# First attention's three loads of y issued in the fifth turn of the patch stage instead of at its end

## The diff under test

The wait for the first four y stores and the three loads move from behind the loop over turns into turn 5 of it, behind the load of the next patches and ahead of the wait for that turn's y. Nothing else is changed.

```diff
                     if 2 < i + 1 < GROUPS:
                         load_patches(i + 1)
+                    if i == 5:
+                        sp.wait_ge(y_stored, 64)
+                        for j in range(XRING):
+                            sp.dma_start(w["part_xs"][:, j, :, :].bitcast(F32), y_dram[j]).then_inc(w["tok_x_loaded"][j], 16)
                     sp.wait_ge(y_ready, 2 * i)
                     for a in range(2):
                         sp.dma_start(y_dram[2 * (i - 1) + a], yT[:, :, span(a, PART)].bitcast(F32)).then_inc(y_stored, 16)
 
-                sp.wait_ge(y_stored, 64)
-                for j in range(XRING):
-                    sp.dma_start(w["part_xs"][:, j, :, :].bitcast(F32), y_dram[j]).then_inc(w["tok_x_loaded"][j], 16)
                 sp.wait_ge(x1_stored, 16 * GROUPS)
```

## What the kernel has to compute

```python
x = jnp.einsum('bchpwq,dcpq->bhwd', xp, patch_w) + patch_b
x = _layernorm(x.reshape(B, -1, D), ln_g, ln_b)
x = x + _sinusoidal_pe(N, D)
def sparse_attn(y):
    qkv = (y @ qkv_w + qkv_b).reshape(B, nW, WIN, 3, NH, dh)
    ...
identity = x
x = ff(x)                 # y: end of the patch stage
x = sparse_attn(x)        # first attention ("tok")
x = x + identity
```

## The kernel as it stood

| what | value |
|---|---|
| time, median of 3 runs | 1146.31 us (1144.5 to 1147.77) |
| time of the profiled execution | 1136.36 us |
| its span | 1134.6 us |
| TensorE matmul busy | 1080.3 us, 95% of the span |
| VectorE, ScalarE, GpSimd busy | 66%, 52%, 44% |
| one `patch_raw` load: 1536 KB, issue to landing | 8.0 us |
| one `part_xs` load of y: 384 KB, issue to landing | 2.8 to 5.0 us |
| first matmul of the first attention: TensorE idle before it | 4.99 us, ended by the load of `part_xs` |

### Its profile

One profiled execution on the slowest core, in us unless ns is written; L12 is line 12 of the kernel. 1 busy time (PEld: TensorE's weight loads), 2 busy tenths in 40 slices (PEclk: granted clock), 3 DMA queues, 4 the chain that ended last, 5 costly groups with the idle time before them and its releaser, 6 DMA issues. The chain is left out here.

```text
span 1134.6 us, 28217 instructions
## 1 busy us (share of the span) xinstructions
PE 1080.3 (95%) x10569; PEld 910.2 (80%) x10569; DVE 746.7 (66%) x1589; ACT 591.3 (52%) x1070; POOL 498.1 (44%) x703
## 2 busy tenths in 40 slices
PE   8999999899998999998999988987999989999997
PEld 8988898578886888876777776665888878999987
DVE  4767676388885787755777765862888854445533
ACT  0333334278874555645777755753787843332331
POOL 3466646277775321116766641311777741111110
PEclk9999999999999999999999989999999999999999
DMA  8742231223231110100000004761233312222321
GB/s 281 182 150 98 97 139 42 84 71 114 86 99 44 43 55 28 55 29 1 3 3 2 3 3 126 237 226 30 86 101 102 86 44 65 78 58 57 80 63 43
DMA packets 101197, 90.57 MB, mean 80 GB/s; under 512 B 20439, under 2 KB 94746, under 8 KB 100060
## 3 DMA queue, kind: packets, MB, share of 16 engines
q1 hardware_dynamic: 101084, 89.03, 26.3%
HBM read 54.27 MB, written 34.74 MB: 78 GB/s over the span
## 5 line engine op out<-in xcount | busy, mean ns | idle before, releaser
L538 POOL TENSOR_TENSOR patch_hT_low<-patch_hT,patch_hT_high 128x512 fp32r<-128x512 f32 x48 | 65.6, 1387 | 12.8 <-DVE patch_hT_high L587 12.5
L224 PE MATMUL last_ps_f<-weights_fc,last_hT 128*128 128x192 f32 x384 | 67.0, 328 | 0.8 <-ACT last_hT L1995 0.8
L224 PE MATMUL patch_ps_patch<-front_patch_w,patch_raw 128*128 128x192 f32 x384 | 65.1, 326 | 2.0 <-DMA patch_raw<-in_patches 1.9
L224 PEld LDWEIGHTS patch_ps_patch<-front_patch_w,patch_raw 128*128 128x128 f32 x384 | 62.5, 190 | 2.9 <-issue 2.1
L224 PEld LDWEIGHTS last_ps_f<-weights_fc,last_hT 128*128 128x128 f32 x384 | 62.2, 190 | 2.6 <-ACT last_hT L1995 1.7
L1995 ACT ACTIVATE last_hT<-last_ps_h,weights_ffn_shift 128x512 f32<-128x512 f32 x48 | 33.1, 690 | 58.9 <-PE last_ps_h L277 58.9
L2023 POOL TENSOR_TENSOR last_rstd<-last_vare,last_power 128x4 f32<-128x4 f32 x8 | 8.1, 1015 | 121.9 <-DVE last_vare L2056 121.9
L511 ACT ACTIVATE patch_hT<-patch_ps_h,weights_ff_b 128x512 f32<-128x512 f32 x48 | 33.1, 690 | 54.3 <-PE patch_ps_h L277 48.3
L919 POOL TENSOR_TENSOR ffn_probs<-ffn_probs,ffn_rtotal 128x768 f32<-128x768 f32 x32 | 47.1, 1473 | 26.9 <-DVE ffn_rtotal L979 26.8
L919 POOL TENSOR_TENSOR tok_probs<-tok_probs,tok_rtotal 128x768 f32<-128x768 f32 x32 | 47.2, 1473 | 26.5 <-DVE tok_rtotal L979 26.5
L1444 ACT ACTIVATE mlp_hT<-mlp_ps_h,weights_ff_b 128x512 f32<-128x512 f32 x48 | 32.5, 678 | 44.7 <-PE mlp_ps_h L277 44.4
(11 more groups left out here) (327 smaller groups left out, 3377.7 us busy)
## 6 DMA issues: line engine op xcount, KB each, us to landing
patch_raw<-in_patches SPq DMA_DIRECT2D x8, 1536.0 KB, 8.0
scratch_y<-front_yT SPq DMA_DIRECT2D x16, 384.0 KB, 3.2
weights_part_xs<-scratch_y SPq DMA_DIRECT2D x16, 384.0 KB, 3.5
scratch_zn<-router_znT SPq DMA_DIRECT2D x16, 384.0 KB, 3.8
weights_part_xs<-scratch_zn SPq DMA_DIRECT2D x16, 384.0 KB, 3.5
ffn_res<-scratch_zb SPq DMA_DIRECT2D x16, 200.0 KB, 3.0
scratch_x<-patch_x SPq DMA_DIRECT2D x8, 384.0 KB, 4.3
tok_res<-scratch_x SPq DMA_DIRECT2D x16, 192.0 KB, 2.7
```

Of the source, the lines that this page charges most:

```text
L224: last = pe.matmul(out, a, b, start=(n == 0), stop=(n == len(lhs) - 1))
L538: pool.tensor_tensor(hT_low[:, k, :], hT[:, k % HRING, :], hT_high[:, k, :].bitcast(F32), ALU.subtract).then_inc(h_low, 1)
```

## Measured

Run time went down by 0.91%.

The first timing gave 1134.46 us (median of 4 runs, 1130.14 to 1135.9) against 1145.4 us (1143.98 to 1147.77): a ratio of 0.9909, interval 0.9879 to 0.9938, or 10.9 us. Two further timings of the same kernel, of 12 runs each, gave 0.994 (0.9918 to 0.9963) and 0.9943 (0.992 to 0.9965). The change makes the kernel faster by about 0.6%, and single runs of the changed kernel lie up to 11 us apart. One run of 1928.22 us, of the kernel before with 11 more spare matmuls, had a mean granted clock of 0.781 and is left out of everything that follows.

The account below looks back on a forecast made before the run. The prediction took SyncE and the transfers to bound the kernel at the boundary of patch stage and first attention. Earlier start 3.3 plus clock 1.1 made 4.4 us less, giving 1141.9 us, range 1139.8 to 1144.0.

Parts of the forecast that it names:

- Earlier block and landed part: Between patch stage and first attention: with the issue moved away and part 0 landed, TensorE's first matmul comes 3.3 us earlier.
- two ways to it: At that boundary: block start about 209.9 us after SyncE is ready, or first matmul at 209.8 by second attention's handover; both 3.3 us.
- Clock: First attention's first projection: after shorter TensorE idle, ten matmuls take about 1.2 us instead of 2.4; 1.1 us kept.
- Nothing absorbs the gain: Behind the boundary: a serial pipeline start and a stage with TensorE nearly always busy should absorb none of the 4.4 us.
- Three loads in turn 5 are hidden: Patch stage, turn 5: loads stand behind a patch load landing in about 8 us of some 22; no added time.
- The forecast slower way: Turn 5: loads delay the patch load, starving TensorE once and lowering its clock; about 1149 us; chance of slower 0.03.
- the boundary's 4.4 us: Between patch stage and first attention: whole forecast gain, 3.3 us of earlier start plus 1.1 us of clock.

## Looking back

### Why the prediction was right at the boundary and wrong in the time

The time forecast was 1141.9 us, with a range of 1139.8 to 1144.0, for a gain of 4.4 us; the first timing gave 1134.46, a gain of 10.9. Over many runs the gain is 7.0 us by the means. **The main cause of the faster time is that the next block opens earlier with its input in place and TensorE's clock up: 4.48 us in the traces, 2.09 of SyncE's issue, 0.93 of the wait for landing and 1.46 of clock.** The same boundary was seen in three traces of the changed kernel (19.94 to 19.98 us from the spare matmuls that end the patch stage to the attention's first own load) and two of the unchanged (24.43 and 24.44). The other 2.5 of the 7.0 us are clock in other stages, and their cause stays open.

- Earlier block and landed part, 3.3 us forecast: 3.02 measured. The forecast had two ways to it. One took 1.59 us of idle time for TensorE from the second attention's start, which gives 3.4 and not the 3.3 it states; it was 1.97, because SyncE, still issuing the last y stores until 209.71, arrives 0.5 us after TensorE and holds the block. The other let the block open 1.1 to 1.2 us after SyncE's last issue; it took 1.35 (209.71 to 211.06). With three loads nobody waits for put back at the stage's end, the block opened 2.09 us later again, so it is the issue and not the landing that held it.
- Clock, 1.1 us forecast: 1.46 measured. Only the ten matmuls of the first projection had been counted, and they gave 1.06; the four vector products behind them ran slow too and gave another 0.41. With nothing changed but 11 more spare matmuls, which cut the idle time before the first attention from 4.99 to 2.62 us, the first matmul took 0.36 us instead of 0.55 and the stretch from there to the attention's first own load took 1.47 us less.
- Nothing absorbs the gain: right. 3.5 us of lead, after a start of the run that was 0.98 us slower, are the same at 225 and at 482 us.
- Three loads in turn 5 are hidden: right. Their issue ended at 125.89, the next duty of SyncE came at 143.18, and TensorE was busy for 102.86 us of the stretch from 100 to 204 us in both traces.
- The forecast slower way, the patch load of that turn delayed and TensorE starved, did not happen: that load landed in 8.2 us, against 8.0.

**The step that failed is the last one: the boundary's 4.4 us were taken for the whole difference in time, the clock of all other stages was put at no change, and a range of 2.1 us to either side was set around a time counted from the median of three runs, 1146.31.** Those runs lay within 3.3 us, but the profiled execution of the same kernel, 1136.36 us, stood 10 us under them. What stood in its place has two parts. First, the draw: the first four runs of the changed kernel had a mean of 1133.7 us and a mean clock of 0.992, all 28 have 1136.3 and 0.9897; the four of before had 1145.6 and 66 have 1143.3. Of the first difference of means, 11.9 us, 2.5 and 2.4 us were that. Over the 28 and 66 runs the difference is 7.0 us (standard error 0.7). Second, within these 7.0 are the 4.5 of the boundary and 2.5 us of clock in other stages, which the forecast had not at all. The first pair of traces shows one such piece: behind the same idle stretch in the cosine attention, 0.46 us of work in two, the clock fell to 0.50 for some 7 us in the one and stayed in the other, and 2.5 us came from that. Both traces of the kernel before fell there; of the three of the changed kernel one did, which also fell in the patch stage. So such falls come and go from run to run, at the same few places of the program; that the kernel before has more of them on average (mean clock 0.9854 over 66 runs, 0.9897 over 28) is measured, its cause is not. Giving back most of the boundary's time with 19 more spare matmuls (the first attention then 1.07 us and not 4.48 us ahead) left the mean clock at 0.9896, so the start time of the later stages, at least by its 3.4 us, does not explain it, as far as 12 runs can tell (standard error of that mean clock 0.0011).

By the Trainium skill, page "TensorE: Matmul & The Clock Gate", section "What's actually happening", the period over which activity is judged runs freely and does not begin anew with a kernel, so the number of slow matmuls varies between runs of one kernel. The traces agree on the variation: the same idle stretch was followed by 0.50 in one execution and by 1.00 in another. They don't show why the mean differs between kernels.

### What to carry to other kernels

A transfer that a later stage needs first is best issued as soon as its source is complete, not as the last act of the stage: it cost its landing time, its issue time on a queue that the stage's end waits for, and, through TensorE's idle stretch, the clock of the matmuls behind. Price a boundary by laying two traces over each other at the last common work, since that repeated within 0.05 us where medians of four runs were 4 us off the difference of many. Before forecasting a change of under 0.5%, look at the spread of the granted clock between runs; it may be wider than the effect, and the range has to hold it.

### What the runs showed of the hardware that had not been expected

- Three issues by SyncE with no reader held the next block by 2.09 us: the block opened 1.17 us after SyncE's last issue in one kernel (211.00 to 212.17) and 1.35 us after it in the other (209.71 to 211.06).
- After 4.08 and 4.99 us of idle time at the boundary the granted clock was 0.50, after 1.09, 1.97 and 2.62 us it was 1.00. In the middle of a stage, a stretch with 0.46 us of work in two microseconds was followed by either.
- In eight traces of five kernels the clock fell at the same few places of the program, in four combinations outside the boundary, two of which were seen in traces of different kernels.
- With the same program, mean clock from 0.984 to 0.995 and time from 1129.83 to 1140.92 us: 0.94 us for each 0.001 of mean clock.
- TensorE's added spare work of 4.29 us delayed the first attention by 3.41 us only, as long as SyncE was the last at the boundary.
